# A state-space block and a gated feed-forward on one core: the first unit's setup by halves, one staging buffer per raw weight tile, and the first unit's states summed by identity products

### What does this kernel compute?

```python
def ssm(hidden, z, ...):                        # z = layernorm(x), read as (b, channel, t)
    x = einsum("ed,bld->bel", in_proj_w, hidden)
    u = silu(causal_conv4(x, conv_w) + conv_b)  # one 4-tap filter a channel
    dt_lo, Bm, Cm = split(einsum("ke,bel->bkl", x_proj_w, u), (16, 16, 16))
    delta = softplus(einsum("er,brl->bel", dt_proj_w, dt_lo) + dt_proj_b)
    A = -exp(A_log)
    # for each time step t:
    state = state * exp(delta_t * A) + (delta_t * u_t) * B_t
    y_t = sum_over_n(state * C_t)
    return swapaxes((y + D * u) * silu(z), 1, 2)

def ffn(x, w_gate, w_up, w_down):
    return (silu(x @ w_gate.T) * (x @ w_up.T)) @ w_down.T

x = x + ssm(ctx, layernorm(x), ...)
x = x + ffn(layernorm(x), ...)
```

### What does the change do?

- Each of the 16 raw tiles gets a staging buffer and semaphores of its own (the last eight in `wd`, whose own load moves to unit 1, with one semaphore a pair of tiles). Nine tiles are loaded ahead of the first unit, seven in it; the stores of low parts move into unit 0. GpSimd makes 13 low parts, VectorE 3 (before 6 and 10).
- The first unit's tanh, logarithm, step, copy and products run by halves of the channels, the step on VectorE; so does unit 1's step.
- In unit 0 GpSimd no longer pairs and adds. TensorE sums `acc` and the 16 scaled states by products with the identity in two PSUM banks (`tally`), and VectorE gates that sum in unit 1.
- Slots move: those of the projections and turns in every unit by one or so, and separate lists hold for the last two units' tiles.

```diff
-SPLIT_IN = (0, 1, 2, 3, 4, 5, 6, 7, 2, 3, 4, 5, 0, 1, 2, 3)
-POOL_SPLITS = (0, 1, 2, 3, 4, 5)
-DVE_SPLITS, DVE_LATE_SPLITS = (6, 7, 8, 9), (10, 11, 12, 13, 14, 15)
+HIGH_FIRST = 9
+POOL_SPLITS, POOL_LATE_SPLITS, DVE_SPLITS = (0, 1, 2, 4, 6, 8), (9, 10, 11, 12, 13, 14, 15), (3, 5, 7)
+TILE_SLOTS = ((8, 9, 9, 10, 11, 12, 12, 13, 14, 14, 15, 16, 17, 18, 19, 19),
+              (6, 7, 7, 8, 8, 9, 9, 10, 10, 11, 11, 12, 12, 13, 13, 15),
+              (8, 9, 10, 11, 12, 13, 14, 15, 16, 17, 18, 19, 20, 21, 22, 23))
+DOWN_SLOTS = (((10, 11, 12, 12, 13, 14, 14, 14, 15, 15, 17, 18, 19, 19, 20, 20),
+               (9, 9, 10, 10, 10, 11, 11, 12, 12, 13, 13, 14, 14, 15, 15, 15),
+               (10, 11, 12, 13, 14, 15, 16, 17, 18, 19, 20, 21, 22, 23, 24, 25)),
+              ((20, 21, 21, 21, 21, 22, 22, 22, 22, 22, 23, 23, 23, 23, 23, 23),
+               (16, 16, 16, 16, 16, 16, 16, 16, 16, 16, 17, 17, 17, 18, 18, 18),
+               (26, 26, 26, 26, 26, 26, 26, 26, 26, 26, 26, 26, 26, 26, 26, 26)))
-YTURN_SLOT = [2, 3]
-XPROJ_SLOT = 9
-DT_SLOT = [11, 12]
-STEP_SLOT = 15
+YTURN_SLOTS = ((1, 2), (1, 2), (1, 2), (1, 2))
+XPROJ_SLOT = 8
+DT_SLOT = (10, 11)
+STEP_SLOT = 14
...
             load_xch(0)
-            for tile in range(RAWS):
+            for tile in range(HIGH_FIRST):
                 load_raw(tile)
-            store_low(0)
-            load_ctx(1)
-            store_low(1)
-            store_low(2)
-            load_raw(8)
-            store_low(3)
-            load_raw(9)
             store_rows(0)
             load_brow(0, 0)
             load_crow(0, 0)
             load_brow(0, 1)
             load_crow(0, 1)
...
-            for tile in (12, 13, 14, 15):
+            load_ctx(1)
+            for tile in range(HIGH_FIRST, HIGH_FIRST + 4):
                 load_raw(tile)
...
                     if not inside and u == 0:
-                        for tile in ((10,), (11,), (12,), (13,), (14,), (15,), (), ())[jp]:
+                        if HIGH_FIRST + 4 + jp < HT:
+                            load_raw(HIGH_FIRST + 4 + jp)
+
+                        for tile in ((6, 7), (0, 1, 9), (2, 3, 10), (4, 11), (5, 12), (8, 13), (14,), (15,))[jp]:
                             store_low(tile)
                         if jp == PAIRS - 2:
-                            for i in range(RAWS):
-                                sp.wait_ge(low_stored[i], 16 * splits(i))
-                            for i in range(LOWS):
-                                sp.dma_start(wlow[i][:].bitcast(F32), low_parts[i]).then_inc(wlow_loaded[i], 16)
                             load_x2(0, 0)
...
+                    if not inside and u == 1:
+                        if jp < LOWS:
+                            sp.wait_ge(low_stored[jp], 16)
+                            sp.dma_start(wlow[jp][:].bitcast(F32), low_parts[jp]).then_inc(wlow_loaded[jp], 16)
+
+                        sp.wait_ge(low_stored[PAIRS + jp], 16)
+                        some = slice(2 * jp, 2 * jp + 2)
+                        sp.dma_start(wd[:, some, :], w_down[:, some, :]).then_inc(wd_loaded[jp], 16)
...
+            def tally(n):
+
+                if n == 0:
+                    pe.wait_ge(dt_read, 2)
+                    pe.wait_ge(acc_started, 1)
+                    for i in range(2):
+                        nc.tensor.matmul(ps[TILE_BANK[i]][:], ident[:],
+                                         acc[0][:, 2 * i:2 * i + 2, :].rearrange("p e t -> p (e t)"), start=True, stop=False)
+                pe.wait_ge(scaled, n + 1)
+                for i in range(2):
+                    mm = nc.tensor.matmul(ps[TILE_BANK[i]][:], ident[:],
+                                          st[n % SBUFS][:, 2 * i:2 * i + 2, :].rearrange("p e t -> p (e t)"),
+                                          start=False, stop=(n == NST - 1))
+                mm.then_inc(tallied, 1)
...
+                    if not inside and NST * u + n in range(1, NST + 1):
+                        tally(NST * u + n - 1)
...
-            for tile in range(4):
-                split_high(tile)
-            tanh_u(0)
-            for tile in range(4, 8):
+            split_high(0)
+            split_high(1)
+            first_tanh_u(0)
+            split_high(2)
+            split_high(3)
+            first_tanh_u(1)
+            for tile in range(4, 7):
                 split_high(tile)
             take_rows(0)
-            split_high(8)
-            split_high(9)
+            for tile in range(7, HIGH_FIRST):
+                split_high(tile)
             soften(0, 0, 0)
             soften(0, 0, 1)
             soften_exp(0)
-            soften_ln(0)
-            copy_step(0, 0)
+            first_soften_ln(0)
+            first_soften_ln(1)
+            first_copy_step(0)
+            first_copy_step(1)
...
-                    if scans and n % 2 == 1:
+                    if not inside and u == 0 and n % 2 == 1 and n // 2 < len(POOL_LATE_SPLITS):
+                        split_low(POOL_LATE_SPLITS[n // 2])
+                    if scans and (inside or u > 0) and n % 2 == 1:
                         pair(u, n // 2)
                         add(u, h, n // 2)
...
+            def first_step_u(i):
+
+                dve.wait_ge(soft_step if i else first_ln, 2 if i else 1)
+                half = slice(2 * i, 2 * i + 2)
+                nc.vector.tensor_tensor(delta[0][:, half, :], delta[0][:, half, :], tmp[:, half, :], ALU.add
+                                        ).then_inc(delta_ready if i else first_step, 1)
...
+            def first_gate_y():
+
+                dve.wait_ge(tallied, NST)
+                dve.wait_ge(zgate_ready, 1)
+                for i in range(2):
+                    half = slice(2 * i, 2 * i + 2)
+                    g = nc.vector.tensor_tensor(gate[:, half, :], ps[TILE_BANK[i]][:].rearrange("p (e t) -> p e t", e=2),
+                                                gate[:, half, :], ALU.mult)
+                g.then_inc(yg_ready, 1)
...
+                if isinstance(u, int) and NST * u + n < NST + SBUFS:
+                    wait(dve, tallied, NST * u + n - SBUFS + 1)
...
-                    if not inside and u == 0 and n < 12 and n % 2 == 1:
-                        split_low(DVE_LATE_SPLITS[n // 2])
+                    if not inside and u == 1 and n == 1:
+                        first_gate_y()
...
+                    if not inside and u == 0 and n == 15:
+                        second_step_u()
```

More of the change, by code:

```diff
@@ L58 @@
 ACC_SLOT = 10
-SOFT_SLOT = [12, 13]
+SOFT_SLOT = (11, 12)
 SOFT_EXP_SLOT = 13
 SOFT_LN_SLOT = 14
-STEP_SLOT = 15
[L63 to L72, removed]
+STEP_SLOT = 14
+RSTD_Y_SLOTS = (3, 2, 3, 3)
+RSTD_Z_SLOT = 2
+SILU_Z_SLOT = 8
+ADD_Y_SLOTS = ((1, 2), (1, 2), (1, 2), (1, 2))
+STATS_Y_SLOTS = (3, 2, 3, 3)
+SHIFT_Y_SLOTS = (4, 3, 4, 4)
+CONV_SLOT = ((4, 4, 4), (6, 6, 6))
+STATS_Z_SLOT = 2
+TAKE_LOW_SLOTS = ((7, 7), (5, 5), (7, 7), (7, 7))
+SHIFT_Z_SLOT = 4
 SILU_U_SLOT = 8
-FINISH_SLOT = [4, 8]
+FINISH_SLOTS = ((4, 8), (4, 8), (0, 5), (10, 15))
 TILE_BANK = (0, 1)
@@ L146, in build @@
                *(gu[:, 4 * q:4 * q + 4, :].rearrange("p k t -> p (k t)") for q in range(4)),
-               acc[1][:].rearrange("p e t -> p (e t)"), delta[1][:].rearrange("p e t -> p (e t)")]
+               acc[1][:].rearrange("p e t -> p (e t)"), delta[1][:].rearrange("p e t -> p (e t)"),
+               *(wd[:, 2 * q:2 * q + 2, :].rearrange("p k t -> p (k t)") for q in range(HT // 2))]
         waiter = sb("waiter", [P, 1])
@@ L164, in build @@
         small_loaded = sem("small_loaded")
-        raw_loaded = [sem(f"raw_loaded{i}") for i in range(RAWS)]
+        raw_loaded = [sem(f"raw_loaded{i}") for i in range(HT)]
         high_made = sem("high_made")
@@ L168, in build @@
         dve_low_made = sem("dve_low_made")
-        low_stored = [sem(f"low_stored{i}") for i in range(RAWS)]
+        low_stored = [sem(f"low_stored{i}") for i in range(HT)]
         wlow_loaded = [sem(f"wlow_loaded{i}") for i in range(LOWS)]
-        wd_loaded = sem("wd_loaded")
+        wd_loaded = [sem(f"wd_loaded{i}") for i in range(PAIRS)]
         ctx_loaded = sem("ctx_loaded")
@@ L202, in build @@
         tanh_ready = sem("tanh_ready")
+        first_tanh = sem("first_tanh")
+        first_u = sem("first_u")
+        first_ln = sem("first_ln")
+        first_step = sem("first_step")
+        first_copy = sem("first_copy")
+        tallied = sem("tallied")
         conv_started = sem("conv_started")
@@ L229, in build @@
         block = stack.enter_context(nc.Block())
[L231 to L237, removed]
         def schedule(eng, unit):
@@ L255, in stages, with phase @@
             return scans, prepares, turns, downs
+        def phase(u, inside):
+            return 0 if inside or u < UNITS - 1 else u - UNITS + 2
         def due(slots, u, n, inside, lag=0):
@@ L324, in load_raw @@
             def load_raw(tile):
-                wait(sp, low_stored[SPLIT_IN[tile]], 16 * turn(tile))
```

(137 more changed lines are left out.)

42 lines of the change are left out of this document (15 added, 27 removed), and 5 rows, old and new, of the table DOWN_SLOTS.

### Where does the old version spend its time?

How to read it: one execution, slowest core, us unless ns; L and a number is a source line. 1 busy time by engine, 2 the same in 40 slices (tenths; PEclk the granted TensorE clock), 3 DMA queues, 4 the chain that set the end, 5 groups by cost and what they waited for, 6 DMA issues and landing times.

```text
span 906.4 us, 12515 instructions
## 1 busy us (share of the span) xinstructions
PE 711.7 (79%) x3968; PEld 538.8 (59%) x3968; DVE 687.8 (76%) x1027; ACT 452.6 (50%) x956; POOL 641.2 (71%) x439
## 2 busy tenths in 40 slices
PE   2401202599889998999799889997999898999997
PEld 1201101477647874778468656785677657867883
DVE  4499949988898799978987799888987888631220
ACT  4675834566356645764566446664567344210110
POOL 4479999787878786879788867888788887700000
PEclk8555555599989999999899999999999988999999
DMA  8585694488636964596359654886488657722420
GB/s 328 202 302 171 189 314 118 95 257 263 187 86 174 299 193 111 159 314 218 102 143 287 183 159 118 238 285 165 90 236 244 184 114 218 226 93 75 158 71 23
DMA packets 59797, 167.51 MB, mean 185 GB/s; under 512 B 6976, under 2 KB 7360, under 8 KB 59728
## 3 DMA queue, kind: packets, MB, share of 16 engines
q1 hardware_dynamic: 33808, 72.28, 23.5%
q10 hardware_dynamic: 17856, 65.02, 20.9%
q0 software_dynamic: 8064, 29.36, 17.5%
HBM read 124.43 MB, written 12.85 MB: 151 GB/s over the span
## 4 chain that ended last, share of the span: by engine, by line
PE 48%; DVE 22%; issue 10%; ACT 9%; POOL 4%; DMA 3%; ACTq 1%; SPq 1%; DVEq 1%; POOLq 0%
PE ps L506 26%; PE ps L486 16%; DVE st L976 8%; DVE st L957 3%; DVE st L971 3%; ACT ps_da L662 3%; PE ps L431 2%; DVE gu L1026 2%; POOL st L809 2%; DVE ps L922 2%; DMA brow<-bc_rows 1%; PE ps L453 1%; DMA low_parts<-gu 1%; ACT gate L581 1%; ACT gu L682 1%
## 5 line engine op out<-in xcount | busy, mean ns | idle before, releaser
L809 POOL TENSOR_TENSOR st<-st,crow 128x1024 f32<-128x1024 f32 x128 | 312.4, 2453 | 65.7 <-DVE st L976 60.7
L506 PE MATMUL ps<-xhigh,whigh 128*128 128x256 f32 x1024 | 318.8, 311 | 27.9 <-DVE gu L1026 16.0
L662 ACT ACTIVATE ps_da<-delta,decay 128x255 f32<-128x255 f32 (+1 forms) x512 | 221.3, 467 | 201.1 <-DVE st L976 109.1
L506 PE MATMUL ps<-xlow,whigh 128*128 128x256 f32 x1024 | 290.6, 284 | 0.0
L506 PE MATMUL ps<-xhigh,wlow 128*128 128x256 f32 x1024 | 290.6, 284 | 0.0
L486 PE MATMUL ps<-wd,gu 128*128 128x512 f32 x512 | 245.4, 611 | 19.6 <-DVE gu L1026 17.0
L506 PEld LDWEIGHTS ps<-xhigh,whigh 128*128 128x128 f32 x1024 | 195.4, 191 | 62.0 <-issue 34.6
L506 PEld LDWEIGHTS ps<-xlow,whigh 128*128 128x128 f32 x1024 | 195.5, 191 | 14.5 <-issue 14.5
L506 PEld LDWEIGHTS ps<-xhigh,wlow 128*128 128x128 f32 x1024 | 195.3, 191 | 0.0
L976 DVE TENSOR_TENSOR_SCAN st<-ps_da,carry,st 128x256 f32<-128x256 f32 x256 | 175.3, 733 | 2.2 <-DVE st L957 1.7
L957 DVE TENSOR_TENSOR st<-ps_du,brow 128x1024 f32<-128x1024 f32 x128 | 154.7, 1209 | 15.9 <-DMA acc<-st 8.8
(11 more groups left out here) (75 smaller groups left out, 539.6 us busy)
## 6 DMA issues: line engine op xcount, KB each, us to landing
wlow<-low_parts ACTq DMA_DIRECT2D x124, 512.0 KB, 4.3
acc<-st POOLq DMA_DIRECT2D x56, 512.0 KB, 6.0
brow<-bc_rows SPq DMA_DIRECT2D x64, 256.0 KB, 4.7
crow<-bc_rows SPq DMA_DIRECT2D x64, 256.0 KB, 3.4
gu<-in_w_gu SPq DMA_DIRECT2D x10, 512.0 KB, 5.0
low_parts<-gu SPq DMA_DIRECT2D x10, 512.0 KB, 5.0
xch<-in_x SPq DMA_DIRECT2D x4, 1024.0 KB, 9.2
wd<-in_w_down SPq DMA_DIRECT2D x8, 512.0 KB, 5.1
```

The costliest lines, as they stand in the source:

```text
L506: mm = nc.tensor.matmul(bank[:, i * L:(i + 1) * L], weights, data[:, k, :], start=(k == 0 and m == 0), stop=(k == DT - 1 and m == 2))
L662: a = nc.scalar.activation(ps_da[i][:, e, 1 - h:], delta[h][:, et, 1 - h:], ACT.Exp, scale=decay[:, et, n:n + 1])
L809: nc.gpsimd.tensor_tensor(s[:], s[:], crow[n // 2 % 2][:, n % 2:n % 2 + 1, :].broadcast_to([P, ET, L]), ALU.mult).then_inc(scaled, 1)
```

### How fast was the old version?

| | |
|---|---|
| median of 3 runs | 906.5 us (904.58 to 908.78) |
| profiled execution | 908.29 us, span 906.4 us, mean granted TensorE clock 0.889 |
| busy share of the span | TensorE 79%, VectorE 76%, GpSimd 71%, ScalarE 50% |
| chain that ended last | TensorE 48%, VectorE 22%, issue 10%, ScalarE 9%, GpSimd 4%, DMA 3% |
| first `feed_state` (L957) starts | 46.0 us |
| last `feed_state` starts | 779.4 us |

### What happened to the run time?

Change in run time: -3.0%.

The changed kernel takes 877.8 us (876.63 to 881.59), against 905.6 us for the kernel before in the same comparison: a ratio of 0.970, 95% interval 0.968 to 0.972. The profiled executions are 906.4 us and 876.9 us long, a difference of 29.5 us.

A forecast was written before the change was run, and what follows sets the result against it. Bounds: a staging chain in the head, TensorE and VectorE together in steady units, TensorE alone at the end. From 906.5 us, about 27 off the head and 7 off the tail, steady units within 4: 872 us, range 854 to 890.

The forecast's parts named there:

- Pairs and accumulates leave GpSimd, VectorE was the full engine, so nothing more is counted: Unit 0: pairing, accumulate transfers and final add leave GpSimd; no further gain counted, as VectorE was full (19.79 of 20 us).
- Six subtractions leave VectorE, 8 us: Unit 0: six weight subtractions (1.20 us each in the chain, one 2.95 us) leave full VectorE, gaining about 8 us.
- The 12.69 us for the next unit's row fall to 4: Head: the next unit's row, 12.69 us behind queued weight loads, should take about 4 us, as those loads now follow it.
- The first state 14 us sooner: Head: softplus some 11 us earlier through a buffer per tile; halves and the step on VectorE save about 3 us more.
- Identity products at half clock hold the state buffers, 3 us: Unit 0: TensorE's identity products at granted clock 0.50 hold four state buffers; a cost of 3 us was charged.
- Steady units within 4 us: Steady units: slots move by one, expected to change the time by at most 4 us either way.
- Tail 7 us: End, from about 742 us: starting the last-but-one unit's tiles two slots earlier fills some TensorE waits, gaining about 7 us.

### Why was the prediction right in sum and wrong in its terms?

The prediction was 872 us (854 to 890), faster; measured were 877.8 us. The sum held because errors in its terms offset one another, and that is luck. By the traces 22.1 us were gained ahead of the second unit's product, where 27 were forecast; 7.3 us from there to the last unit's product, where none was counted; and 0.1 us behind it, where 7 were.

**Main cause.** The gain has two parts of about one size. The shorter first two units give 19.4 us (886.7 us with every slot table put back); the moved slots give 16.3 us when they are put alone into the old kernel (889.8 us of 906.1). In the first two units the identity products, which relieve GpSimd, decide: added alone to the old kernel they make 898.6 us of 907.25, and taken out of the new one they cost 12 us. That kernel without them took 890.6 us of 907.25, the same ratio (0.983) as the slots alone, so without them the new staging, the halves and the moved subtractions bring nothing over the slots; beside them these three are worth 12 us (ratios 0.991 and 0.978, with the old slots in both). Head and slots together give 27.8 us, 8 us less than their sum, and by the traces the loss lies in the tail.

**"Pairs and accumulates leave GpSimd, VectorE was the full engine, so nothing more is counted": this step failed.** VectorE was 99% busy in the window that was read (60 to 80 us), but that window is not the end of the unit. There GpSimd was behind: it was busy almost without a break until 141 us, VectorE waited 3.4 and 0.9 us for accumulating transfers and 6.1 us behind the step that stood in GpSimd's queue. The identity products alone shorten the first unit's stretch by 11.4 us (84.19 to 72.75). A page of the Trainium skill, GPSIMD Engine Reference, section Engine selection, says that two-input elementwise work is about twice as slow on GpSimd as on VectorE. The traces agree: the subtraction of 128 x 1024 values takes 2.35 us on GpSimd and 1.2 us on VectorE, so each one that moved to GpSimd needed room there, and the identity products made it.

**"Six subtractions leave VectorE, 8 us": failed.** The 8 us did leave VectorE (71.9 to 63.7 us busy in the first unit), but with the pairs still on GpSimd the unit became longer: 89.49 us, against 84.19 in the kernel before and 81.73 with the moved slots alone, with VectorE waiting 22.8 us for state buffers. With the identity products in place and every slot as before, the new staging and the moved subtractions shorten the unit by 0.7 us (72.75 to 72.01); the 69.96 us of the whole change come with the slots. No run moved the subtractions by themselves.

**"The 12.69 us for the next unit's row fall to 4": mis-sized.** The transfer stood in the chain with 12.69 us, but most of it ran while VectorE waited for the step anyway; VectorE's own wait for the row was 2.75 us (3.7 us with the identity products alone, where it no longer waits for the step as long). That wait is gone.

**"The first state 14 us sooner": mis-sized, it was 7.9 us.** Softplus began at 27.2 us and not at about 24: with the loads ahead, the path goes over the input's activation, TensorE's two small projections (1.96 and 3.79 us) and their copies. Halves and the step on VectorE took 0.3 us from the rest of the way (11.2 to 10.9 us), not 3: the two halves of the step take 3.24 us on VectorE, against 2.34 us in one piece on GpSimd. The forecast left out what GpSimd does beside them (kernel after, start us, us):

```profile
14.61 4.66 POOL L830 TENSOR_TENSOR x<-x,whigh 128x1024 fp32r<-128x1024 f32 x2 [13.02 <-ACT whigh L693]
17.15 5.43 DVE L971 SCALAR_TENSOR_TENSOR u<-tmp,u 128x512 f32<-128x512 f32 x2
19.24 2.80 POOL L830 TENSOR_TENSOR gu<-gu,whigh 128x1024 fp32r<-128x1024 f32 x1
...
33.24 2.34 POOL L830 TENSOR_TENSOR wd<-wd,whigh 128x1024 fp32r<-128x1024 f32 x1
33.49 3.24 DVE L978 TENSOR_TENSOR delta<-delta,tmp 128x512 f32<-128x512 f32 x2 [2.50 <-ACT tmp L590]
```

The two halves of the activation (`u`) take 2.67 and 2.84 us, where the whole took 1.62 us in the kernel before; the first half of the step (`delta`) takes 2.64 us and the second 0.68. Each of the three long ones starts while a weight subtraction runs on GpSimd and ends 0.55 us after it. That VectorE waited for GpSimd there is read from these times; no run took the subtractions away.

**"Identity products at half clock hold the state buffers, 3 us": it cost nothing.** They keep TensorE busy 46.7 of 70 us, the granted clock there rises from 0.52 to 0.81, and in this unit VectorE never waits for them.

**"Steady units within 4 us": failed.** The slots alone shorten the way from unit 1's to unit 7's product by 8.9 us: in units 2, 4 and 6 TensorE no longer waits 2 to 3 us for the convolution, and its granted clock is 0.98 in place of 0.96. Units 3 and 5 gain nothing; there one tiny VectorE instruction takes 2.8 us in place of 0.13 (see the tail). In the full change the same stretch gained 7.3 us, although its unit at the loop's return is 4.0 us longer than before (below).

**"Tail 7 us": right for the slots alone, lost in the full change.** With the slots alone the tail falls from 210.8 to 203.1 us; in the kernel after it stays at 210.8 us. Two things take it back. The first is one tiny VectorE instruction in the last unit (the shift of the mean, 128 x 2). It takes 2.38 us where it takes 0.13 us with the slots alone:

```profile
688.36 2.38 POOL L842 TENSOR_TENSOR st<-st,crow 128x1024 f32<-128x1024 f32 x1
688.38 2.38 DVE L1078 SCALAR_TENSOR_TENSOR ynb<-ymv,yr 128x2 f32<-128x2 f32 x1
```

It starts 0.02 us after a product on GpSimd and ends with it; with the slots alone it starts 0.16 us ahead of that product. In all ten cases, over the eight kernels, in which this instruction takes more than 2 us, it ends 0.02 or 0.03 us behind a GpSimd product. TensorE then stands idle 2.0 and 0.8 us (with the slots alone 0.8 us), and behind that it runs 6.7 us at a granted clock of 0.50 (1.2 GHz, the lower of its two levels) over products that take 4.0 us at 1.00 with the slots alone. So by the end of the last unit but one TensorE is 5 us later, counted from unit 7's product. The second: after the unfilled normalization the last unit's first three tiles run slow, 11.39 us in place of 8.81, at a granted clock of 0.77 in those 12 us; with the slots alone the clock stays 1.00 over the same idle stretch, and why it fell in one kernel only stays open. With nine products moved into that stretch those three tiles took 8.81 us again and the tail fell by 3.2 us, but the last unit's first tile started only 0.5 us sooner: the turn of y (its transposes) before it came 2.3 us sooner and there waited for GpSimd's gate behind the last scans, and the nine products then kept TensorE some 3 us beyond the first normalized rows. That the tiny instruction waits for GpSimd is read from its times and was not tested by a run.

### What carries over to other kernels?

- An engine that is full in a window near the middle of a stage need not be the one that ends it: read the last ten microseconds of the stage and ask whose queue the next stage's first instruction stands in. Here GpSimd, 88% busy over the stage, ended it, and VectorE, 85% busy, did not.
- A transfer's length in the chain is an upper bound of what its removal brings; the wait of the engine that uses it is nearer to the price (here 12.69 us in the chain, 2.75 us of waiting).
- A small VectorE instruction that takes long may be waiting for a large one on GpSimd: look for one that ends with it. Here 128 x 2 values took 2.38 us beside a GpSimd product and 0.13 us ahead of one.
- Before gains of a head and of a schedule are added, run each alone: here 19.4 and 16.3 us made 27.8.

### What did the runs show that was not expected?

Three units stand ahead of the loop, and not two; its two passes hold units 3 and 4, then 5 and 6. The unit that begins at the loop's return (unit 5) is longer than its neighbours, and more so with the identity products: 96.0 to 96.7 us in the three kernels without them, 98.9 to 101.9 us in the five with them. Before and after, by windows of TensorE alone (length, busy time, granted clock, DMA share, GB/s):

```profile
504.40:600.81 96.41, 86.98 (x500) 0.98 0.66 192
```

```profile
474.54:574.99 100.45, 88.29 (x501) 0.93 0.62 183
```

At the return the engines sit idle with nothing to wait for: in the kernel after VectorE 3.02 us, ScalarE 4.91 us and TensorE 2.32 us, and TensorE once more for 2.64 us. All five kernels with identity products show such a stall of TensorE (2.6 to 2.9 us); in the three without them none there is over 1.3 us. The Trainium skill, Runtime: NRT & Kernel Launch, section Instruction fetch mechanics, says that a taken branch breaks the sequential prefetch of instructions and can stall the engine; the idle times at the return agree, but no run here separates the fetch from other causes, nor says why the second stall follows the identity products.
